# Attention operands written in place: a doubled query/key projection, three operand sets, no DMA moves

## The diff under test

The projection weights and biases are laid out as two blocks of 128 columns, query columns twice and key columns twice, and each block is projected by itself. Each projection is evicted directly into the operand tiles; a copy by GpSimd makes `key_h1`. There are three operand sets instead of two. The probabilities of odd heads go to the tiles `h`, `ln` and a part of the arena, which makes room for the third set; some later tiles have other places in the arena. The weights of a head load without waiting for the moves of another.

```diff
-            def move_parts(n):
-                sp.wait_ge(qk_hi_ready, 2 * n + 2)
-                if n >= B:
-                    sp.wait_ge(scores_done, (n - B) * NS + NS)
...
-            for n in range(HEADS):
-                if n % B == 0 and n // B + 1 < H:
-                    load_head(n // B + 1)
-                move_parts(n)
+            for hd in range(1, H):
+                load_head(hd)
...
# GpSimd
-            for i in range(2):
+            for i in range(SETS):
...
                 fill(query_lm[i], slice(DK, P), zero, L).then_inc(pool_const, 1)
                 fill(key_h1[i], slice(DK, P), zero, L).then_inc(pool_const, 1)
...
                 for at in MAX_AT:
                     fill(key_h1[i], slice(at, at + QT), minus_one, L).then_inc(ones_ready, 1)
...
-                pool.tensor_tensor(w_head_hi[:], w_head[:], zero[:].broadcast_to([P, P]), ALU.add).then_inc(w_head_split, 1)
+                pool.tensor_copy(w_head_hi[:], w_head[:]).then_inc(w_head_split, 1)
...
+            def copy_keys(n, c):
+                cols = slice(HALF * c, HALF * (c + 1))
+                pool.wait_ge(qk_hi_ready, n * PARTS_QK + 2 * c + 2)
+                pool.tensor_copy(key_h1[n % SETS][0:DK, cols], key_hl[n % SETS][0:DK, cols]).then_inc(keys_copied, 1)
# ScalarE
-                act.activation(qk_hi[:, cols], pj[c][:], ACT.Identity, bias=b_heads[:, n // B:n // B + 1]).then_inc(qk_hi_ready, 1)
+                to = (query_hh, key_hl)[kind][n % SETS][:, cols]
+                act.activation(to, pj[kind][:], ACT.Identity, bias=b_heads[:, kind, n // B:n // B + 1]).then_inc(qk_hi_ready, 1)
...
             def exp_head(n):
+                if n + 2 < HEADS:
+                    high_parts(n + 2, 0)
+                    high_parts(n + 2, 1)
                 for c, (half, i, first, width) in enumerate(s_chunks):
...
-                    if c < 2 and n + 2 < HEADS:
-                        high_parts(n + 2, c)
+                    if c in (1, 2) and n + 2 < HEADS:
+                        high_parts(n + 2, c + 1)
+                    act.activation(probs(n, c), st[c % 2][:, before:before + width], ACT.Exp, scale=DK ** -0.5).then_inc(probs_ready, 1)
# VectorE
-                dve.scalar_tensor_tensor(out=qk_lo[:, cols], in0=pj[c][:], scalar=b_heads[:, n // B:n // B + 1], in1=qk_hi[:, cols], op0=ALU.add, op1=ALU.subtract).then_inc(qk_lo_ready, 1)
+                rows = (slice(0, DK), slice(DK, P))[kind]
+                high = (query_hh, key_hl)[kind][n % SETS][rows, cols]
+                to = (query_lm, key_hl)[kind][n % SETS][rows, cols]
+                dve.scalar_tensor_tensor(out=to, in0=pj[kind][rows, :], scalar=b_heads[rows, kind, n // B:n // B + 1], in1=high, op0=ALU.add, op1=ALU.subtract).then_inc(qk_lo_ready, 1)
...
             def vector_step(n):
+                if n + 2 < HEADS:
+                    low_parts(n + 2, 0)
                 if n + 1 < HEADS:
                     maxima(n + 1, 0, 1)
+                if n + 2 < HEADS:
+                    low_parts(n + 2, 1)
...
# TensorE
-                product3(pj[c][:], (w_head_hi[:], w_head_lo[:]), (ln_hi[:, x], ln_lo[:, x])).then_inc(qk_done, 1)
+                product3(pj[kind][:], (w_head_hi[:, kind, :], w_head_lo[:, kind, :]), (ln_hi[:, x], ln_lo[:, x])).then_inc(qk_done, 1)
...
-                    pe.wait_ge(rows_moved[b], (n // B + 1) * 64)
+                    pe.wait_ge(qk_lo_ready, n * PARTS_QK + PARTS_QK)
...
-                    pe.wait_ge(scores_moved[b], (n // B + 1) * 32)
+                    pe.wait_ge(keys_copied, n * 2 + 2)
...
                 scores(n, 0)
                 rows(1)
+                if n + 2 < HEADS:
+                    project(n + 2, 2)
                 scores(n, 1)
+                if n + 2 < HEADS:
+                    project(n + 2, 3)
                 scores(n, 2)
```

More of the change, by code:

```diff
@@ L29 @@
 HEADS = B * H
+PARTS_QK = 4
+SETS = 3
 NEG = -1.0e9
@@ L38 @@
 C8 = float(np.sqrt(0.5))
-POOL_CONSTS = 13
+POOL_CONSTS = 15
 FAST = 256
@@ L122, in tower @@
         rstd = sb("rstd", [P, NT])
-        ARENA = 22528
+        ARENA = 18464
         arena = sb("arena", [P, ARENA])
@@ L135, in part, with probs @@
             return view
[L138 to L152, removed]
+        arena_r = sb("arena_r", [P, 4 * SETS * L], F32R)
+        p_even = part(0, s_first[NS])
+        idle_h, idle_ln = h[:].rearrange("p t d -> p (t d)"), ln[:].rearrange("p t d -> p (t d)")
+        p_tail = part(4608, s_first[NS] - s_first[9])
+        def probs(n, c, first=0, width=None):
+            at = s_first[c] + first
+            width = s_chunks[c][3] if width is None else width
+            if n % 2 == 0:
+                return p_even[:, at:at + width]
+            if c < 5:
+                return idle_h[:, at:at + width]
+            if c < 9:
+                return idle_ln[:, at - s_first[5]:at - s_first[5] + width]
+            return p_tail[:, at - s_first[9]:at - s_first[9] + width]
+        v_all = part(10016, NT, H // 2, 2 * VW)
+        mask_w = part(9088, HALF)
+        masked_rows = part(5376, HALF)
+        query_hh, query_lm, key_hl, key_h1 = ([arena_r[:, L * (SETS * k + i):L * (SETS * k + i + 1)] for i in range(SETS)] for k in range(4))
+        o_t = [part(at, HALF) for at in (5376, 9088)]
         tok_sel = part(0, B * L)
@@ L170, in tower @@
         vocab_col = sb("vocab_col", [P, 1])
[L171 to L176, removed]
+        w_head = sb("w_head", [P, 2, P])
+        w_head_hi = sb("w_head_hi", [P, 2, P], F32R)
+        w_head_lo = sb("w_head_lo", [P, 2, P], F32R)
+        b_heads = sb("b_heads", [P, 2, H])
         max_cols = [sb(f"max_cols{i}", [P, MAX_AT[i] + QT]) for i in range(2)]
@@ L195, in tower @@
         acc_f = part(17048, FT, D)
-        moe_t = part(18200, FT * P)
-        wsel_t = part(19352, FT * P, rows=slice(0, E))
+        moe_t = part(2048, FT * P)
+        wsel_t = part(3200, FT * P, rows=slice(0, E))
         of = part(0, B, RES, D)
@@ L205, in tower @@
         hid_g = [part(4096 * i, FC, L) for i in range(2)]
-        acc_g = part(18464, TB, D)
+        acc_g = part(8192, TB, D)
         fwd_single = sb("fwd_single", [P, 258])
@@ L279, in tower @@
         qk_lo_ready = sem("qk_lo_ready")
-        rows_moved = [sem("rows_moved0"), sem("rows_moved1")]
-        scores_moved = [sem("scores_moved0"), sem("scores_moved1")]
+        keys_copied = sem("keys_copied")
         w_v_split = sem("w_v_split")
@@ L408, in _ @@
             sp.dma_start(pout_w[:], a["pout_w"].rearrange("p (c d) -> p c d", d=D)).then_inc(fourier_loaded, 16)
-            def move_parts(n):
-                b = n % B
-                low, high = slice(0, DK), slice(DK, P)
-                sp.wait_ge(qk_hi_ready, 2 * n + 2)
-                if n >= B:
-                    sp.wait_ge(scores_done, (n - B) * NS + NS)
[L417 to L423, removed]
             def load_head(hd):
@@ L497, in _ @@
             pool.memset(mask_w[:, 0:HALF - P], 0.0).then_inc(pool_const, 1)
-            for i in range(2):
-                first = 4 * i + 5
-                pool.wait_ge(pool_const, first)
+            for b in range(B):
+                for first in (0, VW + DK):
+                    pool.memset(v_all[:, b * TB:(b + 1) * TB, :, first:first + 2], 1.0).then_inc(pool_const, 1)
+            for i in range(SETS):
+                pool.wait_ge(pool_const, 2 * i + 9)
                 fill(query_lm[i], slice(DK, P), zero, L).then_inc(pool_const, 1)
                 fill(key_h1[i], slice(DK, P), zero, L).then_inc(pool_const, 1)
-                pool.wait_ge(pool_const, first + 2)
+                pool.wait_ge(pool_const, 2 * i + 11)
                 for at in MAX_AT:
@@ L507, in _ @@
                 pool.wait_ge(ones_ready, 2 * i + 2)
-                for first in (0, VW + DK):
-                    pool.memset(v_all[:, i * TB:(i + 1) * TB, :, first:first + 2], 1.0).then_inc(pool_const, 1)
             pool.wait_ge(pool_const, POOL_CONSTS)
@@ L541, in mask_probs @@
                 for c in diagonal:
-                    block = p_t[n % 2][:, s_first[c]:s_first[c] + P]
+                    block = probs(n, c, 0, P)
                     pool.wait_ge(probs_ready, n * NS + c + 1)
@@ L548, in next_head @@
                 if n // B + 1 < H:
-                    pool.wait_ge(qk_done, n * 2 + 2)
+                    pool.wait_ge(qk_done, n * PARTS_QK + PARTS_QK)
                     split_head(hd=n // B + 1)
+            def copy_keys(n, c):
+                cols = slice(HALF * c, HALF * (c + 1))
+                pool.wait_ge(qk_hi_ready, n * PARTS_QK + 2 * c + 2)
+                pool.tensor_copy(key_h1[n % SETS][0:DK, cols], key_hl[n % SETS][0:DK, cols]).then_inc(keys_copied, 1)
+            for n in range(2):
+                for c in range(2):
+                    copy_keys(n, c)
             next_head(1)
             for n in range(HEADS):
+                for c in range(2):
+                    if n + 2 < HEADS:
+                        copy_keys(n + 2, c)
```

(86 more changed lines are left out.)

## The computation

```python
qkv = x @ W_in + b_in                       # x: (2, 1024, 128)
q, k, v = jnp.split(qkv.reshape(B, L, 8, 192), 3, axis=-1)
attn = jnp.einsum('bihd,bjhd->bijh', q, k) * scale
attn = attn * mask - NEG * (1.0 - mask)     # causal
attn = jax.nn.softmax(attn, axis=2)
res = jnp.einsum('bijh,bjhd->bihd', attn, v)
return res.reshape(B, L, 512) @ W_out + b_out + x
```

## Baseline

| what | value |
|---|---|
| median of 3 runs | 774.04 us (772.01 to 776.1) |
| profiled execution | 773.8 us, span 772.0 us |
| mean granted TensorE clock | 0.917 of full |
| PE / DVE / ACT / POOL busy, share of the span | 83% / 42% / 34% / 18% |
| chain that ended last | PE 68%, DMA 9%, DVE 8%, POOL 4% |
| row-score matmuls (L1151) | 192, busy 80.9 us, idle before 76.9 us, of it 70.5 us until a DMA into the operand tiles |
| attention steps | about 58 to 418 us of the span; one of them, from its first projection matmul to the next step's, 208.46 to 230.57 us |
| two projection matmuls of 512 columns in a row, starts | 208.78 and 209.00 us |
| eviction of a high part, ACT (L650), 128x512 | mean 690 ns |
| eviction of a low part, DVE (L804), 128x512 | mean 749 ns |

### Profiler output for the unedited kernel

One profiled execution on the slowest core, in us unless ns is written; L12 is line 12 of the kernel. 1 busy time (PEld: TensorE's weight loads), 2 busy tenths in 40 slices (PEclk: granted clock), 3 DMA queues, 4 the chain that ended last, 5 costly groups with the idle time before them and its releaser, 6 DMA issues.

```text
span 772.0 us, 14281 instructions
## 1 busy us (share of the span) xinstructions
PE 639.4 (83%) x5525; PEld 528.5 (68%) x5525; DVE 325.8 (42%) x1026; ACT 262.8 (34%) x490; POOL 142.7 (18%) x226
## 2 busy tenths in 40 slices
PE   4677877767887677778789787999998599999997
PEld 2554665545665555556579676898887489999997
DVE  2655544444554444455424673221227853222222
ACT  2353333222333222233334332444420444433331
POOL 9721111101111110111130151111210210111210
PEclk9897988989898898998899988999999799999999
DMA  6163223333222333322400000001000000001010
GB/s 186 32 159 71 52 53 76 87 82 86 60 50 60 83 87 82 82 64 45 113 16 1 1 1 29 27 27 55 28 28 28 0 1 1 28 29 54 27 41 28
DMA packets 26986, 39.82 MB, mean 52 GB/s; under 512 B 5081, under 2 KB 18145, under 8 KB 26882
## 3 DMA queue, kind: packets, MB, share of 16 engines
q1 hardware_dynamic: 26932, 39.07, 20.4%
HBM read 12.84 MB, written 1.05 MB: 18 GB/s over the span
## 4 chain that ended last, share of the span: by engine, by line
PE 68%; DMA 9%; DVE 8%; SPq 5%; POOL 4%; ACT 2%; issue 2%; DVEq 0%; ACTq 0%; POOLq 0%
PE bank L1335 16%; DMA arena_r<-arena 9%; PE bank L1192 8%; PE bank L1096 7%; PE bank L1177 7%; PE bank L1097 6%; PE bank L1098 6%; PE bank L1151 5%; PE bank L1178 5%; PE bank L1474 3%; SPq L420 2%; POOL arena_r L490 2%; SPq L419 1%; DVE ln L779 1%; SPq L418 1%
## 5 line engine op out<-in xcount | busy, mean ns | idle before, releaser
L659 ACT ACTIVATE arena<-bank 128x512 f32<-128x512 f32 x192 | 92.8, 493 | 237.3 <-PE bank L1178 229.8
L1335 PE MATMUL bank<-w,arena 128*128 128x128 f32 (+1 forms) x1088 | 144.8, 278 | 5.0 <-DVE arena L973 4.2
L1335 PEld LDWEIGHTS bank<-w,arena 128*128 128x128 f32 (+1 forms) x1088 | 135.9, 187 | 18.1 <-DVE arena L973 4.9
L1151 PE MATMUL bank<-arena_r 128*128 128x512 f32 (+1 forms) x192 | 80.9, 422 | 76.9 <-DMA arena_r<-arena 70.5
L819 DVE CUSTOM_DVE_ANT_0 arena<-bank,arena 128x128 f32<-128x128 f32 (+3 forms) x128 | 62.8, 490 | 132.6 <-PE bank L1151 123.4
L1151 PEld LDWEIGHTS bank<-arena_r 128*128 128x128 f32 x192 | 40.9, 214 | 98.2 <-DMA arena_r<-arena 76.3
L544 POOL TENSOR_SCALAR_AFFINE_SELECT arena<-arena 128x128 f32<-128x128 f32 x128 | 37.0, 292 | 308.7 <-ACT arena L659 307.9
L1177 PE MATMUL bank<-arena_r 128*128 128x512 f32 x192 | 85.1, 444 | 2.4 <-ACT arena L659 2.2
L1192 PEld LDWEIGHTS bank<-arena 128*64 128x64 f32 x2304 | 71.5, 138 | 11.3 <-issue 10.0
L1192 PE MATMUL bank<-arena 128*64 128x66 f32 x2304 | 77.8, 225 | 1.4 <-DVE arena L846 1.4
L704 ACT ACTIVATE arena<-bank,b 128x512 f32<-128x512 f32 (+2 forms) x96 | 51.5, 545 | 74.9 <-PE bank L1098 74.9
(11 more groups left out here) (190 smaller groups left out, 950.4 us busy)
## 6 DMA issues: line engine op xcount, KB each, us to landing
arena_r<-qk_hi SPq DMA_DIRECT2D x64, 256.0 KB, 4.3
arena_r<-arena SPq DMA_DIRECT2D x32, 256.0 KB, 4.9
w<-in_w_f SPq DMA_DIRECT2D x16, 256.0 KB, 2.8
w<-in_w_g SPq DMA_DIRECT2D x16, 256.0 KB, 2.9
inverse<-in_inverse SPq DMA_DIRECT2D x1, 896.0 KB
fwd_pair<-in_fwd_pair SPq DMA_DIRECT2D x1, 768.0 KB
w_head<-in_w_qk SPq DMA_DIRECT2D x8, 64.0 KB, 3.7
hidden<-h SPq DMA_DIRECT2D x1, 512.0 KB, 3.2
```

The costliest lines, as they stand in the source:

```text
L659: act.activation(p_t[n % 2][:, s_first[c]:s_first[c] + width], st[c % 2][:, before:before + width], ACT.Exp, scale=DK ** -0.5).then_inc(pr ...
L1151: pe.matmul(sm[m % 2][:, 0:cols], query_hh[b][:, P * j:P * (j + 1)], key_hl[b][:, HALF * c:HALF * c + cols], start=True, stop=True).then_i ...
L1335: mm = pe.matmul(bank[2 + k % RING[layer]][0:rows, 0:D], hid[:, c, P * t:P * t + rows], w2[i][:, c, :], start=(c == 0), stop=(c == FC - 1))
```

## Expected

The prediction took TensorE to bound the attention stage, idle once in each head's step. From 774 us it took 64 us for 14 shorter steps and added 11 us for the start: 721 us, between 700 and 744.

## Timing with the edit

New time over old: 0.9239, so faster.

The kernel after takes 714.28 us (median of 4 runs, 712.73 to 715.84); the runs of before beside it have a median of 773.02 us. The ratio is 0.9239, 95% interval 0.9195 to 0.9284: 58.7 us less. The forecast of 721 us lies 6.7 us above it, and the range from 700 to 744 us holds it.

A forecast was written before the change was run, and what follows sets the result against it.

The forecast's parts named there:

- The wait: In each head's step, TensorE's idle wait for operand rows the DMA moves would go: 4.7 us off per step.
- The clock: After that wait, the stretch at granted clock 0.51 should run at twice the pace: 1.7 to 2.5 us less per step.
- The six matmuls: Six added 512-column matmuls per step, 0.22 us apart at full clock, would cost TensorE 1.4 us.
- The exposed round trip: At the step's head, TensorE-ScalarE-VectorE round trip no longer hidden; next row score waits behind low part and maximum: 1 us.
- The sum of a step: A step of 22.1 us would become about 17.5 us; 14 steps would give back 64 us.
- The start: Before the steps: third set's constant fills, doubled weight split and two added round trips of first heads, about 11 us more.
- The way to slower: Half clock lasts through denser steps, which give nothing back; the start leaves 785 us; chance of slower 0.04.

## Looking back

### Why the prediction was right, and where its terms were off

The main cause: before, a head's query and key parts could move to their partitions only after the last scores of the head two before it, so each of 14 steps left TensorE waiting for DMAs, 70.5 us in all. After the change the parts are in place a step early and TensorE waits for no DMA in that stage. With the wait went the low clock behind it. Steps 1 to 13 (a step is one head of one sequence) fell from 22.58 to 17.41 us on average, and from step 0 to the end of the stage the kernel won 72 us; the longer start took back 14.0 us.

- **The wait, 4.7 us a step: right**, if a little low, as 70.5 / 14 is 5.04 us. But its reason was too narrow. The prediction had it that the wait goes because the change takes the moves away. With the six moves and the single projection of before kept, and only the third operand set added, the kernel took 699.57 us and TensorE waited 0.2 us for the moves; with two sets and the in-place writes, each head projected one step later, it took 702.13 us. Either half of the change ends the wait by itself.
- **The clock: right in its cause, too large in size.** The prediction took 1.7 to 2.5 us a step for the stretch at a granted clock of 0.51. With discarded matmuls put into the wait of the old kernel the clock stayed at 1.00 and a step became 1.28 us shorter. Half the length of the slow stretch was not won back in full here: at full clock TensorE waits longer for ScalarE's exponentials, 0.28 us at a time, 8.6 us in the whole run against 2.2 us in the kernel before, or 0.46 us a step. The Trainium skill, "TensorE: Matmul & The Clock Gate", section "Why this matters for your kernels", asks for no long idle gaps of TensorE between bursts of matmuls, since the clock falls in them. The trace agrees: in the kernel before, the granted clock was 0.51 behind a wait of 4.73 us.
- **The six matmuls, 1.4 us a step: too large.** With the third set, but without them, a step took 16.66 us, so the doubled projection with its evictions costs 0.75 us (17.41 - 16.66), of which 0.1 us is the slower step 1. From 72 to 312 us the kernel without them waits 7.9 us (4.1 + 3.8) for exponentials, about 0.5 us a step; in the kernel after 0.6 us of that wait is left. So a good third of the added 1.4 us fills time in which TensorE would have stood idle; the rest of the difference no run isolated.
- **The exposed round trip, 1 us: wrong in its mechanism.** The prediction expected the next row score to wait behind the low part and the maximum. The second row score of a step waits for nothing. What the DMA wait had hidden is VectorE's write of the preceding head's maxima, which in the kernel before ran from 209.02 to 209.72 us, inside the wait that ended at 214.13 us; the first row score now waits 0.48 us for it in a step.
- **The sum of a step:** -5.04 - 1.28 + 0.75 + 0.5 is -5.07 us, measured -5.17. The prediction had 22.1 - 17.5, or -4.6, from one step that was shorter than the mean, and errors that partly cancel. Over the stage it gave back 64 us where 72 were won, and it put the start at 11 us where it cost 14.0; that the total came within 6.7 us owes something to luck, as these misses have opposite signs.
- **The start, 11 us: too small.** The third set's fills (3.74 + 3.85 us) put the first projection off by 7.65 us, as forecast; the doubled weight split cost nothing there, as with two sets, but the same split, the first projection came at 33.01 us, against 33.21 before. The other 3 us were 6.35 us. Two heads are projected in four parts each instead of two ahead of step 0, twelve matmuls more, and the prediction left out the clock there: matmuls start 0.43 us apart until 50.01 us, 9.2 us behind the first projection, where in the kernel before they do so until 36.33 us, 3.1 us behind it. Two waits for a low part, 0.57 and 0.95 us, come in, and one of 1.27 us goes. With the third set alone the end of this stretch came 8.4 us later than before, with both parts 14.0 us.
- **The way to slower**, a low clock that stays through denser steps, did not come: the granted clock is 1.00 from step 2 to step 13. Only step 1 has a low stretch left, 0.91 on average, and so does the start.

So the change is faster, and each half of it alone is faster still. Against the third set alone (699.57 us) the full change pays 13 times 0.75 us for the doubled projection and 5.6 us more of start; against the in-place writes alone (702.13 us) it pays 12.6 us of start, with steps alike (17.41 and 17.29 us). With those, and only one head projected ahead of step 0, the stretch of 31.06 us took 26.32 us, so 4.7 of the 6.35 us go with the second head. What remains open is why the clock stays low so much longer in the start; no run isolated it.

### What to carry to other kernels

When a transfer ends a wait, ask first what it had to wait for itself: one more buffer let the same DMAs of 4.8 us run under the rest of a step, and TensorE's wait for them fell from 70.5 to 0.2 us at no cost in matmuls. This is what the Trainium skill, "DMA: Bandwidth & Descriptors", section "Rules for kernel authors", advises: issue early, wait late. Count what constant fills and deeper pipelines put ahead of the first step: here 14 us of the 72 us won. And price added work, or a faster clock, by what the next engine lets through: six matmuls of 1.4 us cost 0.75 us, and a half-clock stretch of 3.4 us gave back 1.28 us. Where two measures each end the same wait, time each alone before joining them: either half took about 700 us here, both together 714.28 us.

### What the runs showed of the hardware

GpSimd's fills took about the same time over 4 partitions as over 64: two of 4x1024 took 3.85 us, two of 64x1024 3.74 us. And 18 useless matmuls a step, 14 steps long, made a kernel 18.2 us faster (ratio 0.9767), since they ran in time that was idle anyway and kept the granted clock at 1.00 where it was 0.87.
